# Building the attention mask tile by tile, and two edits at the third normalisation and at the last layer, in a stack of four graph layers

## The chip, the cores and the metric

One core of one Trainium2 chip runs the whole program. The metric is the device time of one execution in microseconds (us), the median of several executions. About 0.2% (1.2 us) is what a measurement of this kernel can tell from no change.

## What is computed

The input `x` has 384 rows (nodes) of 1024 features, with 6144 edges `src`, `dst`, an edge type of 0 to 4 and an edge weight. Four graph layers follow each other, all in float32, each of the form `x = x + layer(relu(layernorm(x)))`:

```
h = relu(layernorm(x))
x = x + attention(h)      # q, k, v through two matrices each, 16 heads of 64, scores + mask, softmax, wo
h = relu(layernorm(x))
x = x + gcn(h)            # (h W1) aggregated by 1/sqrt(degree), relu, W2, aggregated again
h = relu(layernorm(x))
x = x + sage(h)           # h W_self + mean_of_neighbours(h) W_neigh + b, twice, relu between
h = relu(layernorm(x))
x = x + h W.T + b3        # W: zeros [1024,1024] with edge_weight added at [src, dst]
```

The mask of the attention is a table of 384x384: minus infinity where there is no edge, else the softplus of the weight of the edge's type (the last edge of a cell decides), and on the diagonal that of type 3 where there is no edge.

## The kernel before

The 384 rows lie as `NT` = 3 tiles of 128 partitions, the 1024 features as 8 blocks of 128 or two halves of 512 (one half fills a bank of PSUM). Each float32 product is three matmuls of rounded parts (hi times hi, lo times hi, hi times lo; `mm3`, L1294 to L1296), so each operand is split: ScalarE writes the hi part, VectorE subtracts it and writes the lo part. Weights stream by DMA from SyncE's queue through a ring of four slots. Every engine has its own program, written out by hand, and waits on counting semaphores; there is no scheduler.

**The edges** are added to three tables in DRAM (`cells`, one for each chain `c`, `CHAINS` = 3), by 48 indirect DMAs from GpSimd (POOL, L487). The tables are then read back by POOL's own DMA queue into `cells_in[t]`, one buffer for each row tile `t`: table 0 with a plain copy (L503), tables 1 and 2 with adding copies (L500), each in three strips. A reading waits for the one before it on the same tile. Before, all three readings of tiles 0 and 1 come first, then all three of tile 2, and POOL waits in its queue for each. Each cell holds a coded type, a count and a sum of weights.

**The mask** is then made on POOL: for each tile the diagonal's contribution (`away`, L508 and L509), once the four type weights (`sp`, L512 and L513), and for each tile the decoding: a compare with 0 times a weight (L521), three times a compare (L523) and an addition (L524), a compare of the count (L525), a product (L526) and a sum (L527, which raises `mask_ready`). The word compared is first cut to its last two code bits by VectorE (DVE): `kinds(t)`, L980, which DVE runs in the fifth layer of products (L = 4, the values) behind its units 2, 4 and 7 (`TAKE_AT`); ScalarE (ACT) takes the counts and weights out of the cells at the same places (`take_cells`, L675 and L676). `link` after an instruction waits for its end on the same engine.

**The place where the mask is needed** is the last pair of column blocks of the sixth layer of products (L = 5, i = 3). DVE, after the lo parts of two weight units (L877), waits for `mask_ready` of all three tiles and for ACT's blocks, and then adds the mask to the first blocks of scores (`mask_block`, L996), with which the row maxima come. TensorE (PE) has score blocks (L1398) between the tiles of this pair; the block n waits until block n-2 has been read by DVE. After the mask POOL issues three adding DMAs of the row `bo` (L454) and scales the probabilities (L535).

**The third normalisation**: the second layer's last aggregation adds into `x_sb` in six blocks (L1184) with statistics (L881, L885). ACT normalises tiles 0 and 1 (L606), DVE tile 2 in one instruction of 1024 columns (L904, in `norm_tile`). PE turns the tiles into features by rows (`turn_second`, L1634): 8 blocks, with tile 2's part last, each raising `t_up`. ACT (`turn_hi`, L636) and DVE (`turn_lo`, L924) make the hi and lo parts of the 8 turned blocks, on which the first unit of W_self runs (`relu_unit`, L1294 to L1296, block by block as the lo parts come). After the 8 blocks, `norms_hi` (L629) and `norms_lo` (L910) make the hi and lo parts of the unturned tiles, in six pieces of 512 columns ordered by half, which `aggregate` (L1543) needs: its columns 0 to 3 need the three first halves (`n_lo`), 4 to 7 all six.

**The end**: for tile 2, DVE adds the last product of the third layer (L1242), the variance follows (L885), then ACT's root and DVE's reciprocal, and DVE normalises the 384 columns that the last layer reads in two slices (L1281). PE turns them (`turn_end`, L1707) and multiplies (`end_layer`, L1715 to L1719). POOL adds the row `b3` (`brow`) to each tile of `x_sb` in two parts, 384 columns (left) and 640 columns (right) (L573), for tile 2 after the second slice of L1281. DVE adds the product to the left part (`last_add`, L1265), and SyncE stores right and left parts (L394, L398).

## Time and profile before

| what | us |
|---|---|
| median of 3 executions | 609.64 (609.46 to 610.67) |
| the profiled execution | 615.38 |
| its span, first to last instruction | 613.5 |
| PE busy in the span | 584.6 (95%) |
| DVE / ACT / POOL busy | 404.5 / 271.2 / 224.9 |
| mean granted clock of TensorE | 0.993 of full speed |

The span is what all times of the rows are counted in; the execution's own time has 1.9 us around it. PE is busy in 95% of the span. The page's chain that ended last holds PE for 48% of the span, DMA for 16% and POOL for 16%: the latter two are the edges' tables and the mask.

### The profile page before, as it was taken

How to read it: one execution, taken by the hardware profiler on the slowest of the kernel's cores; microseconds unless marked ns; L12 is line 12 of the kernel's file. 1: busy time of each engine (PE TensorE's matmuls, PEld its weight loads, DVE VectorE, ACT ScalarE, POOL GpSimd, SP SyncE). 2: the span in 40 equal slices, each digit the busy share in tenths (PEclk: the TensorE clock that was granted, in tenths of full speed). 3: DMA queues.
4: the chain of work that ended last, by engine and by line, in shares of the span. 5: the costliest groups of instructions: out<-in, count | busy, mean ns of one | idle time of the engine just before them, and what ended most of it. 6: DMA issues, size and time to landing. Idle time of an engine off the chain costs nothing.

```text
span 613.5 us, 9472 instructions
## 1 busy us (share of the span) xinstructions
PE 584.6 (95%) x3486; PEld 543.0 (88%) x3486; DVE 404.5 (66%) x754; ACT 271.2 (44%) x452; POOL 224.9 (37%) x256
## 2 busy tenths in 40 slices
PE   3999999999999969999999999999979999999995
PEld 3999999999999958778999999888779999888885
DVE  6999986766776737998887644432786332525454
ACT  5422244333353427999335644422354333424211
POOL 6957888876359994666101000000020000000013
PEclk9999999999999998999999999999999999999999
DMA  9997575679995645002347344544152344553002
GB/s 238 291 337 144 106 139 119 124 178 233 242 201 137 106 77 104 2 1 35 74 107 164 103 112 154 173 127 136 37 103 75 109 125 138 158 177 113 1 22 81
DMA packets 109228, 78.24 MB, mean 128 GB/s; under 512 B 46713, under 2 KB 101860, under 8 KB 109184
## 3 DMA queue, kind: packets, MB, share of 16 engines
q1 hardware_dynamic: 95872, 62.21, 37.9%
q0 software_dynamic: 13104, 15.42, 13.8%
q8 instruction: 26, 0.43, 0.3%
q14 instruction: 18, 0.15, 0.1%
q10 hardware_dynamic: 208, 0.03, 0.0%
HBM read 70.68 MB, written 6.96 MB: 127 GB/s over the span
## 4 chain that ended last, share of the span: by engine, by line
PE 48%; DMA 16%; POOL 16%; DVE 8%; issue 6%; ACT 4%; SPq 1%; POOLq 0%; DVEq 0%; ACTq 0%
PE ps L1294 14%; PE ps L1296 14%; PE ps L1295 14%; DMA cells<-rows,place 8%; POOL cells L487 4%; DMA cells_own<-cells 3%; POOL tmp L523 3%; DMA tmp<-cells 3%; POOL cells L439 2%; DMA cells<-d_act 2%; ACT b_hi L710 2%; DVE b_lo L1008 2%; POOL tmp L524 1%; PE ps L1543 1%; PE ps L1558 1%
## 5 line engine op out<-in xcount | busy, mean ns | idle before, releaser
L1294 PE MATMUL ps<-a_hi,ring_hi 128*128 128x384 f32 (+1 forms) x352 | 118.6, 337 | 0.9 <-DVE a_lo L924 0.5
L1296 PE MATMUL ps<-a_lo,ring_hi 128*128 128x384 f32 (+1 forms) x352 | 117.8, 335 | 0.0
L1295 PE MATMUL ps<-a_hi,ring_lo 128*128 128x384 f32 (+1 forms) x352 | 117.8, 335 | 0.0
L875 DVE TENSOR_TENSOR ring_lo<-raw,ring_hi 128x1024 fp32r<-128x1024 f32 (+2 forms) x56 | 67.3, 1219 | 54.6 <-ACT ring_hi L585 54.4
L487 POOL DMA_INDIRECT cells<-rows,place x48 | 74.5, 1552 | 23.9 <-issue 11.3
L585 ACT ACTIVATE ring_hi<-raw 128x1024 fp32r<-128x1024 f32 (+2 forms) x56 | 57.5, 1047 | 57.7 <-PE ps L1296 57.7
L868 DVE STREAM_TRANSPOSE ps<-raw 128x1024 f32<-128x1024 f32 x56 | 70.0, 1251 | 1.1 <-DMA raw<-in_L_gnn_wq_dram 0.9
L877 DVE TENSOR_TENSOR ring_lo<-ps,ring_hi 128x1024 fp32r<-128x1024 f32 x56 | 67.4, 1205 | 4.4 <-ACT ring_hi L590 4.2
L1294 PEld LDWEIGHTS ps<-a_hi,ring_hi 128*128 128x128 f32 (+1 forms) x352 | 65.9, 187 | 1.6 <-DVE ring_lo L877 0.7
L1295 PE MATMUL ps<-ring_hi,d_act 128*128 128x512 f32 (+2 forms) x172 | 66.2, 385 | 0.0
L1295 PEld LDWEIGHTS ps<-a_hi,ring_lo 128*128 128x128 f32 (+1 forms) x352 | 65.9, 187 | 0.1
L1296 PEld LDWEIGHTS ps<-a_lo,ring_hi 128*128 128x128 f32 (+1 forms) x352 | 65.9, 187 | 0.1
L1294 PE MATMUL ps<-b_hi,ring_hi 128*128 128x384 f32 x192 | 64.8, 338 | 0.0
L1296 PE MATMUL ps<-b_lo,ring_hi 128*128 128x384 f32 x192 | 64.2, 335 | 0.0
L1295 PE MATMUL ps<-b_hi,ring_lo 128*128 128x384 f32 x192 | 64.2, 334 | 0.0
L590 ACT ACTIVATE ring_hi<-ps 128x1024 fp32r<-128x1024 f32 x56 | 56.9, 1021 | 15.2 <-DVE ps L868 12.1
L573 POOL TENSOR_TENSOR x_sb<-x_sb,mask 128x384 f32<-128x384 f32 (+1 forms) x6 | 7.6, 1286 | 149.4 <-ACT tmp L842 146.0
L1294 PE MATMUL ps<-ring_hi,c_act 128*128 128x256 f32 (+2 forms) x168 | 55.7, 332 | 0.0
L1296 PE MATMUL ps<-ring_lo,c_act 128*128 128x256 f32 (+2 forms) x168 | 55.2, 329 | 0.0
L567 POOL TENSOR_TENSOR adj<-adj,ident 128x128 fp32r<-128x128 f32 x3 | 1.3, 448 | 111.7 <-PE ps L1613 111.7
L690 ACT ACTIVATE b_hi<-ps,bias 128x384 fp32r<-128x384 f32 (+1 forms) x24 | 13.9, 581 | 57.0 <-PE ps L1296 57.0
L785 ACT ACTIVATE tmp<-ps,bias 128x384 f32<-128x384 f32 (+1 forms) x20 | 11.6, 581 | 61.3 <-PE ps L1296 61.3
(245 smaller groups left out, 1284.8 us busy)
## 6 DMA issues: line engine op xcount, KB each, us to landing
raw<-in_L_gnn_W_dram SPq DMA_DIRECT2D x22, 512.0 KB, 3.7
raw<-in_L_gnn_W_self_dram SPq DMA_DIRECT2D x16, 512.0 KB, 4.4
raw<-in_L_gnn_W_neigh_dram SPq DMA_DIRECT2D x16, 512.0 KB, 4.0
cells<-d_act POOLq DMA_DIRECT2D x24, 192.0 KB, 7.5
raw<-in_L_gnn_wq_dram SPq DMA_DIRECT2D x32, 128.0 KB, 5.7
raw<-in_L_gnn_wiq_dram SPq DMA_DIRECT2D x32, 128.0 KB, 7.4
raw<-in_L_gnn_wk_dram SPq DMA_DIRECT2D x32, 128.0 KB, 2.8
raw<-in_L_gnn_wik_dram SPq DMA_DIRECT2D x32, 128.0 KB, 2.9
```

Source lines behind the costliest of these rows:

```text
L439: eng.dma_start(table[:, m], as32(blank[:, m])).then_inc(blanked[c], 16)
L487: eng.indirect_dma_start(cells[c][:, :], bass.IndirectOffsetOnAxis(place[:, g:g + 1], 0), rows[:, g, :], None, bounds_check=N * N + P - 1, ...
L523: link(eng.tensor_scalar(t3, kind, float(c << 23), sp[:, 3, c - 1:c], ALU.is_equal, ALU.mult))
L585: eng.activation(d, r, ACT.Copy).then_inc(w_hi, 1)
L590: eng.activation(ring_hi[:, s, :], flipped(s if bank is None else bank), ACT.Copy).then_inc(w_hi, 1)
L690: eng.activation(LAYER_OUT[L][0][:, bass.ds(o, 1), :], src_, ACT.Identity, bias=bias[:, row]).then_inc(acc_hi, 1)
L868: eng.transpose(to, raw[:, s, :].rearrange("p (b k r) -> p k b r", b=QUADS, r=QW)).then_inc(turned_up, 1)
L875: eng.tensor_tensor(d, r, as32(h), ALU.subtract).then_inc(w_lo, 1)
L877: eng.tensor_tensor(ring_lo[:, s, :], flipped(s if bank is None else bank), as32(ring_hi[:, s, :]), ALU.subtract).then_inc(w_lo, 1)
L1294: eng.matmul(out_, l[0], r[0], start=first, stop=False)
L1295: eng.matmul(out_, l[1], r[0], start=False, stop=False)
L1296: return eng.matmul(out_, l[0], r[1], start=False, stop=last)
```

## The change

It has four edits. (1) The tables are read tile by tile through a function `read_table(c, t)`. Tiles 0 and 1 are read as before, then table 0 of tile 2; the type weights and the three `away` tiles come in front of table 1 of tile 2; table 2 of tile 2 is issued after the first compare and addition of tile 0's decoding. The compare with 0 (L521) moves from POOL to DVE, into `kinds(t)`, which now has two instructions, a `link` between them, and a wait for POOL's type weights (`sp_up`). The result goes to a buffer for each tile (`kind_0`). (2) DVE normalises tile 2 of the third normalisation in two halves, PE waits for each half, and the hi and lo pieces are laid around the turned blocks: on ACT the two pieces of tile 0 ahead of the 8 blocks, on DVE the first piece of tile 0 ahead and the first halves of tiles 1 and 2 directly behind them. (3) At the end POOL adds `brow` to the right part of tile 2 as soon as the variance is there (`var_up`), and to the left part after the second slice. (4) SyncE stores the right part of tile 2 ahead of the left part of tile 1.

```diff
--- before.py
+++ after.py
@@ -130,8 +130,8 @@
         code = [wedge[:, 2, P + j * G:P + (j + 1) * G] for j in range(2)]
         blank = d_act[:, 0:(N * N + P) // P * CELL]
         cells_in = [tmp[:, 0:CELL * N], tmp[:, CELL * N:2 * CELL * N], cells_own[:, 0:CELL * N]]
-        mask_tmp = [tmp[:, 2 * CELL * N:2 * CELL * N + N], tmp[:, 2 * CELL * N + N:2 * CELL * N + 2 * N],
-                    cells_own[:, CELL * N:CELL * N + N]]
+        kind_0 = [tmp[:, 2 * CELL * N:2 * CELL * N + N], cells_own[:, CELL * N:CELL * N + N], row_isd[:, :]]
+        mask_tmp = tmp[:, 2 * CELL * N + N:2 * CELL * N + 2 * N]
         brow = mask[:, :, :].rearrange("p t n -> p (t n)")[:, 0:F]
 
         QUADS = 4
@@ -167,11 +167,11 @@
             c = h % AHEAD * NT
             return buf[:, c:c + NT] if t is None else buf[:, c + t:c + t + 1]
 
-        def wait_normed(eng, n, t):
+        def wait_normed(eng, n, t, half=HALF - 1):
             if t < NORM_ACT[n]:
                 eng.wait_ge(normed_act, sum(NORM_ACT[:n]) + t + 1)
             else:
-                eng.wait_ge(normed_dve, n * NT - sum(NORM_ACT[:n + 1]) + t + 1)
+                eng.wait_ge(normed_dve, n * NT - sum(NORM_ACT[:n + 1]) + t + 1 + (n == 3 or n == 2 and half))
 
         def normed(n, t):
             return tmp_n[:, t, :].rearrange("p (k a r) -> p a k r", a=QUADS, r=QW) if n == 0 else tmp_n[:, t, :]
@@ -248,6 +248,7 @@
         blanked = [sem(f"blanked{c}") for c in range(CHAINS)]
         added = [sem(f"added{c}") for c in range(CHAINS)]
         cells_read = [sem(f"cells_read{t}") for t in range(NT)]
+        sp_up = sem("sp_up")
         kind_up = sem("kind_up")
         adj_raw = sem("adj_raw")
         adj_ready = sem("adj_ready")
@@ -390,7 +391,7 @@
             for k in range(KT):
                 load_rows(wself1, k, U_S1 + k)
             def store_right(t):
-                eng.wait_ge(xb_ready, 2 * t + 2)
+                eng.wait_ge(xb_ready, 2 * t + 2 if t < NT - 1 else 2 * t + 1)
                 eng.dma_start(out[t * P:(t + 1) * P, N:F], x_sb[:, t, N:F]).then_inc(out_done, 16)
 
             def store_left(t):
@@ -400,8 +401,8 @@
             store_right(0)
             store_right(1)
             store_left(0)
+            store_right(2)
             store_left(1)
-            store_right(2)
             store_left(2)
             eng.wait_ge(out_done, 2 * 16 * NT)
 
@@ -489,39 +490,43 @@
                                        compute_op=ALU.add).then_inc(added[c], 16)
             tables = [d[0:N * N, :].rearrange("(t p m) a -> t p (m a)", p=P, m=N) for d in cells]
             strips = [slice(j * CELL * P, (j + 1) * CELL * P) for j in range(STRIPS)]
-            for tiles in ((0, 1), (2,)):
-                for c in range(CHAINS):
-                    eng.wait_ge(added[c], 16 * (G // CHAINS))
-                    for t in tiles:
-                        if c:
-                            eng.wait_ge(cells_read[t], 16 * STRIPS * c)
-                        for m in strips:
-                            if c:
-                                eng.dma_start(cells_in[t][:, m], tables[c][t][:, m],
-                                              accum_op=ALU.add).then_inc(cells_read[t], 16)
-                            else:
-                                eng.dma_start(cells_in[t][:, m], tables[c][t][:, m]).then_inc(cells_read[t], 16)
+            def read_table(c, t):
+                eng.wait_ge(added[c], 16 * (G // CHAINS))
+                if c:
+                    eng.wait_ge(cells_read[t], 16 * STRIPS * c)
+                for m in strips:
+                    if c:
+                        eng.dma_start(cells_in[t][:, m], tables[c][t][:, m],
+                                      accum_op=ALU.add).then_inc(cells_read[t], 16)
+                    else:
+                        eng.dma_start(cells_in[t][:, m], tables[c][t][:, m]).then_inc(cells_read[t], 16)
+
+            for c in range(CHAINS):
+                read_table(c, 0)
+                read_table(c, 1)
+            read_table(0, 2)
+
+            eng.wait_ge(soft_step, 3)
+            link(eng.tensor_tensor(sp[:, 3, :], sp[:, 3, :], sp[:, 2, :], ALU.add))
+            eng.tensor_scalar(sp[:, 3, :], sp[:, 3, :], 1.0 / SCALE, None, ALU.mult).then_inc(sp_up, 1)
 
             eng.wait_ge(ids_flat, 1)
             for t in range(NT):
                 away = mask[:, t, :]
                 link(eng.tensor_scalar(away, iota[:, :], -float(t * P), part[:, 0:1], ALU.add, ALU.is_equal))
                 link(eng.tensor_scalar(away, away, -1.0, -FAR, ALU.add, ALU.mult))
-
-            eng.wait_ge(soft_step, 3)
-            link(eng.tensor_tensor(sp[:, 3, :], sp[:, 3, :], sp[:, 2, :], ALU.add))
-            link(eng.tensor_scalar(sp[:, 3, :], sp[:, 3, :], 1.0 / SCALE, None, ALU.mult))
+            read_table(1, 2)
 
             for t in range(NT):
-                eng.wait_ge(cells_read[t], 16 * STRIPS * CHAINS)
                 cell = cells_in[t].rearrange("p (m a) -> p m a", a=CELL)
-                away, (t2, t3) = mask[:, t, :], mask_tmp[:2]
+                away, t2, t3 = mask[:, t, :], kind_0[t], mask_tmp
                 eng.wait_ge(kind_up, t + 1)
                 kind = cell[:, :, 0].bitcast(I32)
-                link(eng.tensor_scalar(t2, kind, 0.0, sp[:, 3, ETYPES - 1:ETYPES], ALU.is_equal, ALU.mult))
                 for c in range(1, ETYPES):
                     link(eng.tensor_scalar(t3, kind, float(c << 23), sp[:, 3, c - 1:c], ALU.is_equal, ALU.mult))
                     link(eng.tensor_tensor(t2, t2, t3, ALU.add))
+                    if t == 0 and c == 1:
+                        read_table(2, 2)
                 link(eng.tensor_scalar(t3, cell[:, :, 1], 0.0, None, ALU.is_equal))
                 link(eng.tensor_tensor(away, away, t3, ALU.mult))
                 eng.tensor_tensor(away, away, t2, ALU.add).then_inc(mask_ready, 1)
@@ -567,10 +572,15 @@
                 eng.tensor_tensor(d, as32(d), ident[:, :], ALU.subtract).then_inc(adj_ready, 1)
             add_row(2, sb1)
             eng.wait_ge(brow_in, 16)
-            for t in range(NT):
-                wait_normed(eng, 3, t if t < NT - 1 else NT)
+            for t in range(NT - 1):
+                wait_normed(eng, 3, t)
                 for c in (slice(0, N), slice(N, F)):
                     eng.tensor_tensor(x_sb[:, t, c], x_sb[:, t, c], brow[:, c], ALU.add).then_inc(xb_ready, 1)
+            t, left, right = NT - 1, slice(0, N), slice(N, F)
+            eng.wait_ge(var_up, 4 * NT)
+            eng.tensor_tensor(x_sb[:, t, right], x_sb[:, t, right], brow[:, right], ALU.add).then_inc(xb_ready, 1)
+            wait_normed(eng, 3, NT)
+            eng.tensor_tensor(x_sb[:, t, left], x_sb[:, t, left], brow[:, left], ALU.add).then_inc(xb_ready, 1)
 
 
         @block.scalar
@@ -623,10 +633,10 @@
                             eng.wait_ge(var_up, NT + t + 2)
                             eng.activation(rstd[:, t + 1:t + 2], mv[:, t + 1, 1:2], ACT.Sqrt, bias=eps[:, 0:1]).then_inc(std_up, 1)
 
-            def norms_hi(n, dst):
-                for t, c in PARTS:
-                    wait_normed(eng, n, t)
-                    eng.activation(dst[0][:, t, c], tmp_n[:, t, c], ACT.Relu).then_inc(n_hi, 1)
+            def third_hi(t, half):
+                c = slice(half * BANK, (half + 1) * BANK)
+                wait_normed(eng, 2, t, half)
+                eng.activation(c_n[0][:, t, c], tmp_n[:, t, c], ACT.Relu).then_inc(n_hi, 1)
 
             def turn_hi(n, tiles, dst):
                 banks = TURN_BANKS[n // KT]
@@ -817,8 +827,12 @@
             rows_hi(0, U_S0 - 1, b_n, True)
 
             norms(2)
+            third_hi(0, 0)
+            third_hi(0, 1)
             turn_hi(KT, range(KT), a_t)
-            norms_hi(2, c_n)
+            for half in range(HALF):
+                third_hi(1, half)
+                third_hi(2, half)
             aggregated_hi(KT, b_t)
             for o in range(KT):
                 hi_of_unit(U_S0 + 2 * o + 2, (2 * o + 2) % SLOTS)
@@ -904,11 +918,11 @@
                 eng.tensor_scalar(normed(n, t), x_cols(n, t), mv[:, t, 0:1], rstd[:, t:t + 1],
                                   ALU.subtract, ALU.mult).then_inc(normed_dve, 1)
 
-            def norms_lo(n, dst):
-                for j, (t, c) in enumerate(PARTS):
-                    eng.wait_ge(n_hi, (n - 1) * len(PARTS) + j + 1)
-                    eng.scalar_tensor_tensor(dst[1][:, t, c], tmp_n[:, t, c], 0.0, as32(dst[0][:, t, c]), ALU.max,
-                                             ALU.subtract).then_inc(n_lo, 1)
+            def third_lo(j, t, half):
+                c = slice(half * BANK, (half + 1) * BANK)
+                eng.wait_ge(n_hi, len(PARTS) + j + 1)
+                eng.scalar_tensor_tensor(c_n[1][:, t, c], tmp_n[:, t, c], 0.0, as32(c_n[0][:, t, c]), ALU.max,
+                                         ALU.subtract).then_inc(n_lo, 1)
 
             def first_tile_lo(t, dst):
                 for half in range(HALF):
@@ -977,7 +991,10 @@
             def kinds(t):
                 eng.wait_ge(cells_read[t], 16 * STRIPS * CHAINS)
                 kind = cells_in[t].rearrange("p (m a) -> p m a", a=CELL)[:, :, 0].bitcast(I32)
-                eng.tensor_scalar(kind, kind, (ETYPES - 1) << 23, None, ALU.bitwise_and).then_inc(kind_up, 1)
+                link(eng.tensor_scalar(kind, kind, (ETYPES - 1) << 23, None, ALU.bitwise_and))
+                eng.wait_ge(sp_up, 1)
+                eng.tensor_scalar(kind_0[t], kind, 0.0, sp[:, 3, ETYPES - 1:ETYPES], ALU.is_equal,
+                                  ALU.mult).then_inc(kind_up, 1)
 
             def turned_out(L, u, o, s):
                 eng.wait_ge(acc_hi, u + 1)
@@ -1196,9 +1213,19 @@
                     variance(t, NT * (HALF + PAIRS) + b + 1)
                 if b == 4:
                     coefs(2, 1)
-            norm_tile(2, 2)
+            coefs(2, 2)
+            eng.wait_ge(coef_up, 3 * NT)
+            for half in range(HALF):
+                c = slice(half * BANK, (half + 1) * BANK)
+                eng.tensor_scalar(tmp_n[:, 2, c], x_sb[:, 2, c], mv[:, 2, 0:1], rstd[:, 2:3], ALU.subtract,
+                                  ALU.mult).then_inc(normed_dve, 1)
+            third_lo(0, 0, 0)
             turn_lo(KT, range(KT), a_t)
-            norms_lo(2, c_n)
+            third_lo(2, 1, 0)
+            third_lo(3, 2, 0)
+            third_lo(1, 0, 1)
+            third_lo(4, 1, 1)
+            third_lo(5, 2, 1)
             aggregated_lo(KT, row_inv, b_t)
             for o in range(KT):
                 lo_of_unit(U_S0 + 2 * o + 2, (2 * o + 2) % SLOTS)
@@ -1260,7 +1287,7 @@
                                          ALU.max, ALU.subtract).then_inc(t_lo, 1)
 
             def last_add(t):
-                eng.wait_ge(xb_ready, 2 * t + 1)
+                eng.wait_ge(xb_ready, 2 * t + 1 if t < NT - 1 else 2 * t + 2)
                 eng.wait_ge(f_up, t + 1)
                 eng.tensor_tensor(x_sb[:, t, 0:N], ps[:, LAST_OUT[t], 0:N], x_sb[:, t, 0:N],
                                   ALU.add).then_inc(x4_ready, 1)
@@ -1641,8 +1668,8 @@
                 for k in range(KT - 2, KT):
                     for t in range(NT - 1):
                         turned(k, t)
-                wait_normed(eng, 2, NT - 1)
                 for k in range(KT):
+                    wait_normed(eng, 2, NT - 1, k // (KT // HALF))
                     turned(k, NT - 1).then_inc(t_up, 1)
 
             turn_second()
```

## Rows read from the trace of the kernel before

**Rows 1.** DVE's timeline: start us, us, engine, line, operation [idle before it, releaser]

```profile
218.08 2.35 DVE L877 TENSOR_TENSOR ring_lo<-ps,ring_hi 128x1024 fp32r<-128x1024 f32 x2 [0.49 <-ACT ring_hi L590]
228.86 0.56 DVE L996 CUSTOM_DVE_ANT_0 tmp<-ps,mask 128x384 f32<-128x384 f32 x1 [8.43 <-POOL mask L527]
```

**Rows 2.** PE's timeline, around the wait for the mask

```profile
223.95 0.28 PE L1295 MATMUL ps<-ring_hi,b_lo 128*128 128x256 f32 x1
224.07 0.28 PE L1296 MATMUL ps<-ring_lo,b_hi 128*128 128x256 f32 x1
229.96 2.29 PE L1398 MATMUL ps<-d_act,c_act 64*128 64x384 f32 x12 [5.61 <-DVE nmx L996]
...
236.84 1.32 PE L1398 MATMUL ps<-d_act,c_act 64*128 64x384 f32 x12
```

**Rows 3.** A stretch's us; busy PE, PEld, DVE, ACT, POOL; granted clock, DMA share, GB/s

```profile
230.00:235.00 5.00, 5.00 (x25) 4.43 (x26) 3.68 (x15) 3.64 (x13) 3.48 (x5) 0.50 0.93 170
```

**Rows 4.** POOL's timeline, readings of the tables and the mask

```profile
153.54 2.64 POOL L503 DMA_DIRECT2D cells_own<-cells  x3
166.11 2.67 POOL L500 DMA_DIRECT2D cells_own<-cells  x3 [9.92 <-DMA cells_own<-cells]
175.33 2.61 POOL L500 DMA_DIRECT2D cells_own<-cells  x3 [6.55 <-DMA cells_own<-cells]
...
185.47 1.78 POOL L521 TENSOR_SCALAR tmp<-tmp,sp 128x384 f32<-128x384 int32 x1
187.34 1.77 POOL L523 TENSOR_SCALAR tmp<-tmp,sp 128x384 f32<-128x384 int32 x1
...
190.31 1.79 POOL L523 TENSOR_SCALAR tmp<-tmp,sp 128x384 f32<-128x384 int32 x1
...
199.94 1.78 POOL L521 TENSOR_SCALAR tmp<-tmp,sp 128x384 f32<-128x384 int32 x1
```

**Rows 5.** DVE's timeline, units 2 and 7 of the values

```profile
170.19 0.43 DVE L980 TENSOR_SCALAR tmp<-tmp 128x384 int32<-128x384 int32 x1
...
190.45 0.62 DVE L986 SCALAR_TENSOR_TENSOR b_lo<-ps,bias,b_hi 128x384 fp32r<-128x384 f32 x1 [1.26 <-ACT b_hi L690]
190.99 0.42 DVE L980 TENSOR_SCALAR cells_own<-cells_own 128x384 int32<-128x384 int32 x1
```

**Rows 6.** The adding copies of the tables (L500), issue to landing

```profile
DMA to landing us min/median/max: 4.9/7.0/9.3
```

**Rows 7.** PE's timeline, third normalisation

```profile
450.59 0.41 PE L1294 MATMUL ps<-a_hi,ring_hi 128*128 128x384 f32 x1 [0.50 <-DVE a_lo L924]
...
455.65 8.85 PE L1543 MATMUL ps<-adj,c_act 128*128 128x384 f32 x48 [0.62 <-DVE c_act L910]
```

**Rows 8.** DVE's timeline, third normalisation

```profile
448.13 0.81 DVE L904 TENSOR_SCALAR tmp<-x_sb,mv,rstd 128x1024 f32<-128x1024 f32 x1
449.89 3.81 DVE L924 SCALAR_TENSOR_TENSOR a_lo<-ps,a_hi 128x384 fp32r<-128x384 f32 x8 [0.95 <-ACT a_hi L636]
453.62 3.69 DVE L910 SCALAR_TENSOR_TENSOR c_act<-tmp,c_act 128x512 fp32r<-128x512 f32 x6
```

**Rows 9.** DVE's timeline, tile 2 at the end

```profile
603.02 0.26 DVE L885 BATCH_NORM_AGGREGATE mv<-stats 128x2 f32<-128x24 f32 x1
...
603.85 0.67 DVE L1281 TENSOR_SCALAR tmp<-x_sb,mv,rstd 128x128 f32<-128x128 f32 x2
```

**Rows 10.** PE's timeline, the last turning

```profile
605.02 0.49 PE L1707 MATMUL ps<-ident,tmp 128*128 128x128 f32 x3
```

**Rows 11.** POOL's additions at the end, by shape: xcount, busy us, mean ns, idle before

```profile
L573 POOL TENSOR_TENSOR x_sb<-x_sb,mask 128x640 f32<-128x640 f32 x3 | 4.7, 1564 | 0.0
```

**Rows 12.** POOL's timeline at the start, two casts

```profile
3.69 0.51 POOL L424 CAST iota<-iota_i 128x384 f32<-128x384 int32 x1
...
9.70 0.85 POOL L428 CAST wedge<-mask 48x384 f32<-48x384 int32 x1 [2.46 <-DMA wedge<-in_edge_weight_dram]
```

**Rows 13.** DVE's timeline at the start, its normalisation of a tile

```profile
9.37 0.81 DVE L904 TENSOR_SCALAR tmp<-x_sb,mv,rstd 128x1024 f32<-128x1024 f32 x1
```

## The prediction

> **What bounds the kernel now.** I read the page first: PE is busy for 584.6 of 613.5 us, so a change tells only where PE waits. Then I read the list of waits. Apart from the start, its longest entry for PE is one at the mask. I went to the engines' timelines there. DVE has finished its weight parts at 218.08 + 2.35 = 220.43 and then stands still for 8.43 us, released by POOL's last instruction of the mask; its first use of the mask starts at 228.86, so the mask is complete at about 228.7 [rows 1]. PE has work of its own for a while: its last product before the gap starts at 224.07 and ends at 224.35, and it goes on at 229.96, after 5.61 us, 1.25 us behind the mask [rows 2]. Behind the gap the granted clock is 0.50, the 1.2 GHz level, in the whole stretch of 230 to 235 [rows 3]; it had been 1.00 before the idle time.
>
> POOL's timeline says why the mask is late. Table 0 of tile 2 is issued at 153.54, and POOL then sits 9.92 and 6.55 us in its queue for landings, with all mask work behind them. The diagonals and weights take from 177.94 to 185.47, and each tile's decoding 199.94 - 185.47 = 14.47 us [rows 4]. Tile 0's cells were fit to be used at 170.19, where DVE cuts them [rows 5]: 15 us unused.
>
> The other places are smaller: 0.50 and 0.62 us of PE at the third normalisation [rows 7], and the end, where PE turns at 605.02 [rows 10].
>
> **The change part by part.** *Mask.* The diagonals and weights move into the wait behind table 0 of tile 2. They need 7.5 us (185.47 - 177.94), POOL is free at 156.2 and finishes at 163.7; the next issue is released at 166.1 as before [rows 4], so they cost nothing. DVE's new compare has the shape of its cut, 0.43 us [rows 5]; with the wait between them I take 0.55 us more for each tile, bounded by 0.43 and, if it ran as slowly as the same compare on POOL, 1.87 (187.34 - 185.47) [rows 4]. It stands ahead of a transposing, but DVE idles 1.26 us in such a unit [rows 5], so three times 0.55 are hidden; at the upper bound some 0.6 us of delay would go into weight parts that are made two units ahead. Tile 0 is then decoded from about 171.3. A tile costs 14.47 - 1.87 = 12.6 us. After the first compare and addition (190.31 - 187.34 = 2.97 us) POOL is at 174.3 and waits for the landing that releases table 2 at 175.33; its three issues end at 177.94, and the other 9.6 us of tile 0 at 187.6. Tile 1 ends at 200.2; tile 2, whose cut comes at 190.99 [rows 5], at 212.8. The mask is 16 us earlier and has 7.6 us to spare before DVE's 220.43.
>
> So DVE doesn't wait, and PE gets score blocks in time for 224.35. The gain on PE is 5.61 us of idle and what the low clock cost: from 229.96 to 236.84 it ran 12 score products, which take 1.32 us at the full clock, and 24 products at a pace of 0.12 (224.07 - 223.95), 2.88 us: 4.2 instead of 6.88 [rows 2]. That is 2.7 us. Together 8.3, nearly DVE's 8.43. PE's idle starts later than DVE's wait, and the low clock makes up for it. Is something else late next? The row sums and the scaling on POOL hang on the same blocks and come earlier with them; POOL has issued `bo` long before. The attention behind it moves as a whole. Table 2's issue in the middle of the decoding costs nothing as long as it lands by 190.99. Bounds of this part: 0 (below, first rival) and 8.4.
>
> *Third normalisation.* DVE's instruction of 0.81 us [rows 8] becomes two. Half of it is 0.41; the two slices at the end, of 128 and 256 columns, take 0.67 together [rows 9], so a half of 512 lies between 0.41 and 0.67. I take 0.54 for the nearer size: the first half is there 0.27 us earlier, and PE's turning and the first turned block with it. The second half is ready before PE has turned four blocks. DVE's first piece, 3.69 / 6 = 0.62 us, fills the 0.95 us in front of the turned blocks [rows 8]. These start at 449.62 and end at 453.35; the pieces of tiles 1 and 2 then end at 454.58. Before, the third piece ended at 453.62 + 1.85 = 455.47 and PE began the aggregation 0.18 behind it [rows 7, 8]. Now the pieces allow 454.76, and PE's 24 products, begun 0.27 earlier, end at 454.76 too instead of 455.03. Gain 0.9 us. ACT has two pieces more ahead of its first turned block; if they end too late, 0.3 is lost, so the bounds are 0.3 and 0.95. The later halves are hidden behind PE's first four columns, over 4 us of the 8.85 [rows 7].
>
> *End.* The store's new place costs nothing: the last store waits for the last product, not for the right part. POOL's addition to the right part takes 1.56 us [rows 11] and now starts with the variance, which ends at 603.02 + 0.26 = 603.28 [rows 9]; with the passing on of the signal I take 603.35, and it lasts to 604.9, across DVE's slices of 603.85 to 604.52 [rows 9], on which PE's turning depends. Before, it began behind them. Do the two hinder each other? A cast of 384 columns on POOL takes 0.51 us, but the one at 9.70 took 0.85 and ended at 10.55 [rows 12], while DVE's normalisation of the same kind as the slices ran to 10.18 [rows 13]. It looks as if POOL stood still under it, and an exclusion can as well hit the one that comes second. If DVE waits until 604.9, the slices come 1.05 us late, the second to 605.6, and PE, which turned from 605.02 [rows 10] in a row, gets the second part about 0.4 us late. The bounds are 0 and 0.6; I take 0.4 lost. A gain there is excluded, as the last product hangs on PE.
>
> The Trainium skill, "SBUF — State Buffer", section "Who interferes with whom", says that a VectorE `tensor_scalar` in its two-port mode and a GpSimd instruction exclude each other, whichever came first holding the ports for its whole duration. By that rule the sum is the one below; without it, it would be 0.4 us lower. The cast's row agrees with it in the opposite order.
>
> **Sum:** -8.3 - 0.9 + 0.4 = -8.8. The profiled execution took 615.38 us (span 613.5 and 1.9 around it) and would take 606.6. It stands 5.7 us above the median of 609.64, which goes to **600.8 us**.
>
> **The rivals.**
> 1. *The timed runs wait less than the profile.* The 5.7 us between them must lie somewhere. If they lie in POOL's chain ahead of the mask, the timed runs have the mask up to 5.7 us earlier, and PE's gap is 5.61. A half of it there leaves 2.8 us of gap and maybe no low clock: 606.3; all of it leaves 0.5 in sum: 609.1. For it: that chain is made of DMAs and queue waits. Against: nothing in the trace says that they are slower when profiled. Middle 605.
> 2. *A wait behind it takes part of the gain.* The scaling on POOL, or ACT's exponentials, holds PE before the first turned probabilities, so that only the idle of 5.6 is won: -5.6 - 0.5, 603.5. For it: the attention leaves PE little slack. Against: all of them started 8.4 us late only because of the mask.
> 3. *The mask stays last.* DVE's new compare or POOL's issues run so slowly that it ends after 220.43 by several us. It would need over 7.6 us more; up to 3 us of such excess PE covers. Some 605.
> 4. *Slower.* Table 2 of tile 2 is now issued amid POOL's computation, and table 1 after a wait. If POOL's own work holds back the copying, tile 2's cells land after DVE's cut at 190.99, and DVE stands in its queue ahead of the transposings of the next weights, with PE behind it. The issues end at 177.94 and the copies took at most 9.3 us [rows 6], so they land by 187 if they go as now. Each us beyond about 194 (3 us of cover by PE) is a us for PE. It becomes slower than before when they land after 203, 25 us behind the issue; at 206 it is 613. Before, these same copies went beside POOL's diagonals and landed in time, which speaks against it.
> That the change doesn't do what it says is excluded by the order of the queues, apart from rival 3.
>
> **How the numbers follow.** My forecast has a chance of 0.62, with a range of its own of 599.4 to 602.2 (bounds of the normalisation and the end, and 0.5 for the measurement). Rival 1 has 0.20, of which 0.04 falls within 0.2%, 608.4 to 610.9; rival 2 has 0.08; rival 3 has 0.05, of which 0.01 is no change; rival 4 has 0.05. 0.2% is what a measurement can tell here. Faster: 0.62 + 0.16 + 0.08 + 0.04 = 0.90; same 0.05; slower 0.05. The range from 599.4 to 606.8 takes in the forecast, rival 2, and most of rivals 1 and 3, and leaves out some 0.14.
>
> **What would show it.** Right: DVE's wait for L527 is gone, and L527's last instance ends near 213; PE's gap at 224 is gone and the clock stays at 1.00 there; the aggregation (L1543) follows the products without a gap, 0.9 us earlier against the last block of the second layer; DVE's two slices lie right behind POOL's addition of 640 columns. Wrong: a wait of DVE for POOL or for the tables in the values' layer, a new wait of PE in front of L1410 near 230, slices that run inside POOL's addition, or a median that moves by much less than the profile.

## The result, and the profile after

| what | before | changed |
|---|---|---|
| median of the same comparison, us | 612.69 (609.46 to 614.70, 10 executions) | 606.70 (605.61 to 608.08, 10) |
| profiled execution, us | 615.38 | 607.16 |
| its span, us | 613.5 | 605.3 |
| mean granted clock | 0.993 | 0.998 |

The ratio of the times is 0.9913, with a 95% interval of 0.9889 to 0.9936: faster by 0.9%, some 5.3 us. The forecast was 600.8 us, with a range from 599.4 to 606.8. The measured median lies 5.9 us above the forecast, at the very upper end of the range. The profiled execution was forecast at 606.6 and took 607.16. Both readings are explained below. One execution of the kernel before, 618.45 us in the comparison of `e9` to `e11`, fell in a slower state (mean granted clock 0.989) and is left out of the ratios.

First the mask. DVE's timeline of the changed kernel, around its first use of the mask (columns: start, us, engine, line, operation, what is written from what, count; in brackets idle time before it and its releaser):

```profile
218.77 0.42 DVE L1122 TENSOR_TENSOR a_lo<-ps,a_lo 128x256 fp32r<-128x256 f32 x1 [1.60 <-ACT a_lo L708]
219.69 2.36 DVE L891 TENSOR_TENSOR ring_lo<-ps,ring_hi 128x1024 fp32r<-128x1024 f32 x2 [0.49 <-ACT ring_hi L600]
222.10 0.56 DVE L1013 CUSTOM_DVE_ANT_0 tmp<-ps,mask 128x384 f32<-128x384 f32 x1
```

The wait of 8.43 us [rows 1] is gone: the use at 222.10 (third line) has no bracket. POOL's timeline says how early the mask is now:

```profile
155.43 1.19 POOL L510 TENSOR_TENSOR sp<-sp 128x4 f32<-128x4 f32 x1
...
165.18 2.77 POOL L499 DMA_DIRECT2D cells_own<-cells  x3 [1.36 <-DMA cells_own<-cells]
172.85 1.77 POOL L526 TENSOR_SCALAR tmp<-tmp,sp 128x384 f32<-128x384 int32 x1 [4.89 <-DVE tmp L996]
174.71 1.01 POOL L527 TENSOR_TENSOR tmp<-tmp 128x384 f32<-128x384 f32 x1
176.02 2.74 POOL L499 DMA_DIRECT2D cells_own<-cells  x3 [0.30 <-POOL tmp L527]
...
212.82 1.02 POOL L532 TENSOR_TENSOR mask<-mask,row_isd 128x384 f32<-128x384 f32 x1
```

The weights and diagonals run from 155.43 inside the wait for table 0, and the last sum ends at 213.84; 212.8 was forecast. Before, POOL only reached the diagonals at 177.94 [rows 4]. The decoding of tile 0 now begins at 172.85 and is released by DVE's compare for that tile (L996 in its bracket), no longer by POOL's queue. DVE's two instructions of `kinds` for tile 0 are

```profile
171.80 0.42 DVE L994 TENSOR_SCALAR tmp<-tmp 128x384 int32<-128x384 int32 x1
172.26 0.48 DVE L996 TENSOR_SCALAR tmp<-tmp,sp 128x384 f32<-128x384 int32 x1
```

so the new compare takes 0.48 us (0.60 for tile 2, at 193.05). PE's timeline shows what stood at the gap of 5.61 us [rows 2]:

```profile
225.67 0.28 PE L1323 MATMUL ps<-ring_lo,b_hi 128*128 128x256 f32 x1
225.88 1.32 PE L1425 MATMUL ps<-d_act,c_act 64*128 64x384 f32 x12
227.12 0.39 PE L1321 MATMUL ps<-ring_hi,b_hi 128*128 128x256 f32 x1
```

There is no bracket, and the 12 score products take 1.32 us. The windows of the same place (columns: the stretch, its length, busy time of PE, PE's weight loads, DVE, ACT and POOL with the number of instructions, granted clock, DMA share, GB/s) have the clock at 1.00, the 2.4 GHz level, where it had been 0.50 [rows 3]:

```profile
225.00:230.00 5.00, 5.00 (x44) 4.62 (x43) 2.49 (x10) 2.89 (x9) 1.55 (x3) 1.00 1.08 170
230.00:235.00 5.00, 4.61 (x42) 3.62 (x41) 4.06 (x14) 4.27 (x12) 1.94 (x5) 1.00 0.28 42
```

The third normalisation, on DVE:

```profile
441.50 1.00 DVE L1220 TENSOR_SCALAR tmp<-x_sb,mv,rstd 128x512 f32<-128x512 f32 x2
442.41 0.69 DVE L924 SCALAR_TENSOR_TENSOR c_act<-tmp,c_act 128x512 fp32r<-128x512 f32 x1
443.01 3.80 DVE L938 SCALAR_TENSOR_TENSOR a_lo<-ps,a_hi 128x384 fp32r<-128x384 f32 x8
446.73 3.09 DVE L924 SCALAR_TENSOR_TENSOR c_act<-tmp,c_act 128x512 fp32r<-128x512 f32 x5
```

and on PE:

```profile
443.71 0.41 PE L1321 MATMUL ps<-a_hi,ring_hi 128*128 128x384 f32 x1 [0.50 <-DVE a_lo L938]
...
447.80 0.34 PE L1323 MATMUL ps<-a_lo,ring_hi 128*128 128x384 f32 x1
448.16 4.14 PE L1570 MATMUL ps<-adj,c_act 128*128 128x384 f32 x21
```

The 0.50 us ahead of the products stayed, the 0.62 us ahead of the aggregation [rows 7] are gone. The end, on DVE and on POOL:

```profile
595.54 0.26 DVE L899 BATCH_NORM_AGGREGATE mv<-stats 128x2 f32<-128x24 f32 x1
596.16 0.16 DVE L905 RECIPROCAL rstd<-rstd 128x1 f32<-128x1 f32 x1 [0.36 <-ACT rstd L853]
596.36 1.49 DVE L1308 TENSOR_SCALAR tmp<-x_sb,mv,rstd 128x128 f32<-128x128 f32 x2
...
600.30 0.56 DVE L1292 TENSOR_TENSOR x_sb<-ps,x_sb 128x384 f32<-128x384 f32 x1 [0.77 <-PE ps L1746]
```

```profile
595.88 1.56 POOL L581 TENSOR_TENSOR x_sb<-x_sb,mask 128x640 f32<-128x640 f32 x1 [2.16 <-DVE mv L899]
597.92 1.00 POOL L583 TENSOR_TENSOR x_sb<-x_sb,mask 128x384 f32<-128x384 f32 x1 [0.48 <-DVE tmp L1308]
```

The slices start 0.48 us behind POOL's addition and take 1.49 us instead of 0.67 [rows 9].

**Where the 8.2 us between the two profiled executions lie.** I cut both at the same instructions and took differences:

| stretch | before | after | difference | forecast |
|---|---|---|---|---|
| start to DVE's last lo part of the values | 190.45 | 192.06 | +1.6 | 0 |
| from there to PE's first turned probabilities | 47.64 | 39.39 | -8.25 | -8.3 |
| second layer's last row parts on DVE to the aggregation | 21.90 | 21.05 | -0.85 | -0.9 |
| last variance to DVE's last addition | 4.58 | 4.76 | +0.18 | +0.4 |
| behind DVE's last addition | 5.9 | 5.0 | -0.9 | 0 |

The three terms of the sum agree with this pair to 0.2 us. Two stretches that the sum put at nothing moved as well, 1.6 us at the start and 0.9 at the end, and for the greater part they cancel. That the profiled execution came out within 0.6 us of its forecast is therefore partly luck. The missing 5.9 us of the median are in none of these rows; they are in the step from this one execution to the median. Most of the experiments are about that step.

**The 0.9 us at the end** belong to edits 3 and 4, and they come from POOL. POOL's last two additions before the change were

```profile
604.59 2.52 POOL L573 TENSOR_TENSOR x_sb<-x_sb,mask 128x384 f32<-128x384 f32 x2 [3.39 <-DVE tmp L1281]
```

They end at 607.11, 4.09 us behind the start of the last variance. In the changed kernel POOL's last addition ends at 598.92, only 3.38 us behind it, because the 640 columns are already done. The execution ends 6.39 us behind POOL's last addition before, and 6.38 us after. What ends last on any engine, but for semaphore events, is POOL's DRAIN, the instruction with which its program closes (`kernel.py` L52), at 613.3 and at 605.1, 0.2 us ahead of the end of the span. In all 17 profiles of this study the end lies 6.36 to 6.46 us behind POOL's last addition, while it lies 4.99 to 5.94 us behind the start of DVE's. So the end hangs on POOL and not on PE's last product: from the start of the last variance to the end it is 10.48 us before and 9.76 after, 0.7 us less (the 0.9 less the 0.18 by which DVE's last addition comes later). What fills the 6.4 us behind POOL's addition, no run shows.

### The profile page after: what moved, and what is told of

Same layout as the page of the kernel before. It is cut to its first block, busy times and chain, and to the rows that moved or that the text cites. A ratio compares the mean times of both kernels' runs of the same rounds, so it can differ in the third digit from the quotient of the medians.

```text
span 605.3 us, 9476 instructions
## 1 busy us (share of the span) xinstructions
PE 582.6 (96%) x3486; PEld 540.9 (89%) x3486; DVE 407.0 (67%) x758; ACT 271.5 (45%) x452; POOL 220.1 (36%) x253
## 4 chain that ended last, share of the span: by engine, by line
PE 82%; DVE 8%; ACT 5%; issue 2%; DMA 1%; SPq 0%; DVEq 0%; ACTq 0%
PE ps L1321 25%; PE ps L1322 25%; PE ps L1323 25%; ACT b_hi L720 2%; DVE b_lo L1025 2%; PE ps L1570 1%; PE ps L1585 1%; DMA x_sb<-in_x_dram 1%; DVE stats L895 1%; PE ps L1360 1%; PE ps L1640 1%; DVE x_sb L1201 1%; DVE ring_lo L891 1%; ACT tmp L713 1%; DVE b_lo L1192 1%
## 5 line engine op out<-in xcount | busy, mean ns | idle before, releaser
L578 POOL TENSOR_TENSOR x_sb<-x_sb,mask 128x384 f32<-128x384 f32 (+1 forms) x4 | 5.1, 1287 | 145.0 <-ACT tmp L856 145.0
```

## The experiments

My theory after the result (A): DVE's wait for the mask has no fixed length, since it is the difference of two chains that don't depend on each other. In the profiled execution it was long, in many timed ones short, and the sum priced the long one. Rivals: (B) the wait is lengthened by profiling alone; (C) the change itself makes something late elsewhere, such as the 1.6 us at the start. For the end: (D) POOL's addition hinders DVE's slices, against chance.

**One edit at a time.** `e1` has the first edit alone, `e2` the second, `e3` the third and fourth, `e4` the first two. The diffs are the parts of the diff ahead; the core of each:

```diff
 e1, e4
+                    if t == 0 and c == 1:
+                        read_table(2, 2)
 e2, e4
+            third_lo(0, 0, 0)
             turn_lo(KT, range(KT), a_t)
-            norms_lo(2, c_n)
 e3
+            eng.wait_ge(var_up, 4 * NT)
+            eng.tensor_tensor(x_sb[:, t, right], x_sb[:, t, right], brow[:, right], ALU.add).then_inc(xb_ready, 1)
```

> The kernel before with the mask edit alone. Theory A (DVE's stall behind the mask is the gain, and its length differs from execution to execution because POOL's chain of DMAs does): the profile shows no wait of DVE on L532, PE runs on at 1.00 past 224, and the stretch from the values' layer to the first turned probabilities is 8.2 us shorter than in the profile of before; the timed ratio gives what of it the timed executions really had, 3 to 8 us, and the spread of the times is smaller than that of the kernel before, which shares the run. Theory B (the profiled execution overstates the stall because the profile slows it): the same profile, but the timed gain is the same small figure in every comparison, and the spread of before isn't wider.

> The kernel before with the edit of the third normalisation alone. Theory: 0.85 us between the second layer's last block and the aggregation, nothing elsewhere, so -0.85 us (0.14%), too small to tell from no change in the times, but plain in the profile (DVE from its normalisation to the start of L1570's counterpart). Rival: ACT's two early pieces hold back the turned blocks, and under 0.4 us is left.

> The kernel before with the two edits at the end alone. Theory (POOL's addition of 640 columns and DVE's two normalising slices exclude each other): the slices take about 1.5 us instead of 0.67, the last product starts 0.2 us later, the time is 0.2 us longer, which only the profile can show. Rival (only a coincidence of the one profile): the slices take 0.67 us here.

> The changed kernel with the end as before. Theory: DVE's two slices take 0.67 us again, and the stretch from the variance of tile 2 to the last addition is 0.18 us shorter than in the changed kernel; the time is that of the changed kernel or 0.2 us less. Rival: the end's edit saves something in the stores' tail (the profile of the changed kernel had 0.9 us less behind the last addition), then this kernel has that 0.9 us more.

All four were compared with the kernel before at 612.13 (608.38 to 615.36, 35 executions):

| kernel | median | ratio (95%) | DVE's wait on the mask | values to turned probabilities | row parts to aggregation | slices | variance to DVE's last addition | variance to the end |
|---|---|---|---|---|---|---|---|---|
| `e1` | 608.98 | 0.9962 (0.9939 to 0.9984) | none | 39.38 | 21.89 | 0.67 | 4.61 | 10.55 |
| `e2` | 611.87 | 1.0004 (0.9976 to 1.0032) | 7.10 | 45.89 | 21.05 | 0.67 | 4.60 | 10.46 |
| `e3` | 612.12 | 1.0001 (0.9969 to 1.0033) | 6.46 | 44.55 | 21.90 | 1.49 | 4.78 | 9.78 |
| `e4` | 607.99 | 0.9949 (0.9926 to 0.9972) | none | 39.38 | 21.05 | 0.67 | 4.58 | 10.52 |

Each local effect belongs to its own edit and adds to the others: the wait goes only with edit 1, 0.85 us at the normalisation only with edit 2, 1.49 us for the slices only with edit 3, and the shorter end, 9.78 us instead of 10.5, only with edits 3 and 4. The rival in the expectation to `e4` came true: without these two edits the stretch behind DVE's last addition is 5.94 us again, where the changed kernel has 5.00. Edits 3 and 4 were not run apart from each other. But edit 1 alone gave 2.3 us in the times (by the ratio) and not 8.3. The waits of `e2` and `e3`, in which nothing of the mask is touched, were 7.10 and 6.46 us against 8.43: A's variation, in a first form. The gains of edits 2 and 3, 0.85 and 0.7 us, are under what the times can tell here, as the intervals reach 1.4 to 2.0 us to either side; only the traces separate them.

**The kernel before, once more, and with a semaphore that nobody uses.** `e5` is the kernel before with no edit; `e6`:

```diff
         cells_read = [sem(f"cells_read{t}") for t in range(NT)]
+        sp_up = sem("sp_up")
         kind_up = sem("kind_up")
```

> The kernel before, unchanged, for another profile. Theory A (the mask's stall has no fixed length: start of PE and POOL's chain drift against each other): DVE's wait on L527 is other than 8.43 us, by up to some us, and the span follows it. Theory C (the mask edit itself makes the first row tile land late): the load of tile 2 of x makes no wait here, PE's second turning starts near 10.4 and the first unit of the values ends near 161.4, as in the three profiles without the mask edit. If it starts at 12 or later here, C falls.

> The kernel before with one more semaphore declared and not used, in the place of the mask edit's. Theory C1 (the late start comes with the numbering or layout that a further semaphore brings): PE's second turning starts at 12.0 to 12.8 as in the three profiles with the mask edit. If chance or the longer program does it: 10.4 here.

`e5` took 608.54 us with a span of 606.7, `e6` 615.28 with 613.4. DVE's timeline of `e5`:

```profile
219.46 2.36 DVE L877 TENSOR_TENSOR ring_lo<-ps,ring_hi 128x1024 fp32r<-128x1024 f32 x2 [0.49 <-ACT ring_hi L590]
223.97 0.56 DVE L996 CUSTOM_DVE_ANT_0 tmp<-ps,mask 128x384 f32<-128x384 f32 x1 [2.15 <-POOL mask L527]
```

PE's of `e5`:

```profile
225.44 0.28 PE L1296 MATMUL ps<-ring_lo,b_hi 128*128 128x256 f32 x1
225.65 1.32 PE L1398 MATMUL ps<-d_act,c_act 64*128 64x384 f32 x12
```

The same program, profiled too, waited 2.15 us and not 8.43, and PE lost nothing: no gap ahead of the 12 products, clock 1.00 all through, and 39.39 us from the values to the turned probabilities, just what the changed kernel has. B falls: this execution was profiled as the first was. In this execution edit 1 has nothing to win. Of the 6.28 us by which its wait is shorter, 4.9 come from POOL, whose mask ended at 223.83 and not at 228.71, and 1.4 from DVE, which was done with its weight parts at 221.82 and not at 220.43. `e6` waited 7.75 us, and the stretch took 46.82. With `e2`, `e3` and the first one there are five profiled executions without edit 1, and waits of 2.15, 6.46, 7.10, 7.75 and 8.43 us. What they cost, the stretch less 39.39, is 0, 5.2, 6.5, 7.4 and 8.25 us. The mask ended at 223.83 in `e5`, and at 227.42 to 228.75 in the four others; POOL's last indirect DMA began at 126.97 in `e5`, and at 128.95 to 130.46 in the others. So POOL's chain alone moves by nearly 5 us from one execution to the next, up to 3.5 of them ahead of the tables' readings.

C asks for the late start in kernels that hold edit 1, and in them alone. The second group of turnings of PE, which follows the normalisation of tile 2 of `x`, began at 10.42 (before), 10.50 (`e2`), 10.40 (`e3`), 11.01 (`e5`) and 10.37 (`e6`) without it, and at 12.03 (changed), 12.44 (`e1`) and 12.82 (`e4`) with it. That looked like C, and was followed up in the next kernels.

**The changed kernel again, and its mask made later.** `e7` has no further edit. `e8` and `e9` repeat tile 2's compare of the count, which writes the same values, 5 and 10 times:

```diff
+                for _ in range(10 if t == NT - 1 else 0):
+                    link(eng.tensor_scalar(t3, cell[:, :, 1], 0.0, None, ALU.is_equal))
                 link(eng.tensor_scalar(t3, cell[:, :, 1], 0.0, None, ALU.is_equal))
```

> The changed kernel again, beside the others on the same chip. Theory A and C: its profile has PE's second turning at 12 or later again (C) or anywhere from 10.4 to 12.8 (chance). Its median is 0.2 us above or equal to that of the kernel with the mask and the normalisation's edits alone (607.99), by the slices held up at the end; 607.4 to 608.4. Against before: ratio 0.991 to 0.995.

> The changed kernel with tile 2's compare of the count repeated five times more on POOL, 5 x 1.46 = 7.3 us. Theory (7.6 us of spare time ahead of DVE's need, 8.3 in the profile of the changed kernel): the mask ends near 221.2 and the time doesn't change, in all executions; within 0.5 us of the changed kernel. Rival (in timed executions POOL's chain is later or PE's line earlier, so that the spare time is often used up): the median rises by 1 us and more and the spread grows.

> The changed kernel with tile 2's compare of the count repeated ten times more, 10 x 1.46 = 14.6 us: the mask is as late as in the kernel before on the average, with the edits of the normalisation and the end kept. Theory A (the mask's lateness and nothing else makes the times and their spread): the times go back to those of the kernel before less 0.7 us, some near 609 with the full clock, others at 612 to 615 with a mean clock of 0.991 to 0.995; median 610 to 613. In the profile, DVE's wait is 5 to 8 us and the stretch from the last unit of the values to the first turned probabilities follows the earlier five profiles: no cost at a wait of 2.2 us, 5.2 us at 6.5, 8.3 at 8.4. Rival: part of the change's gain comes from elsewhere (the copies, POOL's order), then the times stay at 609 or below with such a wait.

| kernel | median | kernel before in the same comparison | ratio (95%) | mask ends | DVE's wait | values to turned probabilities |
|---|---|---|---|---|---|---|
| `e7` | 607.17 (605.56 to 608.82) | 610.38 (608.59 to 617.61) | 0.9935 (0.9911 to 0.9960) | 212.90 | none | 39.40 |
| `e8` | 607.49 (605.99 to 608.72) | 610.38 | 0.9938 (0.9912 to 0.9964) | 221.60 | none | 39.40 |
| `e9` | 612.92 (612.21 to 614.01) | 613.92 (609.01 to 618.45) | 0.9997 (0.9975 to 1.0019) | 228.96 | 6.41 | 45.46 |

A delay of 7.3 us is free: the mask of `e8` ends 1.0 us ahead of its first use at 222.61. Twice as much brings the wait back, and with it the time of the kernel before, though all four edits are in. But the times of `e9` lie close together, from 612.21 to 614.01, and none is near 609, as its expectation had it. The traces give a reason: in all ten kernels with edit 1 the decoding is released by DVE's compare for tile 0, between 171.6 and 173.9, so the mask and its use hang on the same chain. Of the eight such profiles without added compares, seven have the mask complete 8.3 to 8.4 us ahead of its use, and `e1` 7.3 us. So edit 1 makes the mask early, and it also takes the variation of POOL's DMAs out of the time. PE's timeline of `e9`:

```profile
226.32 0.28 PE L1325 MATMUL ps<-ring_lo,b_hi 128*128 128x256 f32 x1
230.20 2.29 PE L1427 MATMUL ps<-d_act,c_act 64*128 64x384 f32 x12 [3.60 <-DVE nmx L1015]
232.42 0.58 PE L1323 MATMUL ps<-ring_hi,b_hi 128*128 128x256 f32 x1
```

A wait of 6.41 us on DVE is a gap of 3.60 us on PE: the first 2.8 us are covered by PE's products, as 8.43 - 5.61 = 2.8 were in the profile of before. The rest of its price of 6.07 us, 2.5, goes with the low clock behind it: the 12 products take 2.29 us instead of 1.32, and the clock stays low until after 234 (the windows stand in the last section).

`e7` began its second group of turnings at 11.02, with edit 1 in it, like `e5` without (11.01); `e8` and `e9` at 12.56 and 12.66. The added semaphore alone (`e6`, 10.37) makes nothing late.

**The right part in two.** At the end, POOL's early addition is cut to 256 columns, which fit between the variance and the slices; the other 384 of the right part come behind the slices:

```diff
-            eng.tensor_tensor(x_sb[:, t, right], x_sb[:, t, right], brow[:, right], ALU.add).then_inc(xb_ready, 1)
+            eng.tensor_tensor(x_sb[:, t, 2 * N:F], x_sb[:, t, 2 * N:F], brow[:, 2 * N:F], ALU.add)
             wait_normed(eng, 3, NT)
+            eng.tensor_tensor(x_sb[:, t, N:2 * N], x_sb[:, t, N:2 * N], brow[:, N:2 * N], ALU.add).then_inc(xb_ready, 1)
```

> The changed kernel with POOL's addition of 640 columns in two: 384 columns as early as now, 256 behind DVE's slices. Theory (exclusion by whoever came first): DVE's slices begin when the 384 columns end, about 1.0 us behind the variance's signal, so they end some 0.5 us earlier than in the changed kernel, at or just before the time when PE is free; of the 0.18 us lost at the end nearly all comes back. Rival: the slices take 1.49 us whatever POOL's addition has. The times are those of the changed kernel, within 0.3 us.

The expectation names the wrong width for the early part: the code adds 256 columns early and 384 late, and it is by that that the result is read. POOL's and DVE's timelines of `e10`:

```profile
596.98 0.74 POOL L581 TENSOR_TENSOR x_sb<-x_sb,mask 128x256 f32<-128x256 f32 x1 [2.16 <-DVE mv L900]
598.21 1.01 POOL L583 TENSOR_TENSOR x_sb<-x_sb,mask 128x384 f32<-128x384 f32 x1 [0.50 <-DVE tmp L1309]
599.17 1.02 POOL L584 TENSOR_TENSOR x_sb<-x_sb,mask 128x384 f32<-128x384 f32 x1
```

```profile
597.46 0.67 DVE L1309 TENSOR_SCALAR tmp<-x_sb,mv,rstd 128x128 f32<-128x128 f32 x2
```

The slices take 0.67 us again, and from the variance to DVE's last addition it is 4.59 us instead of 4.76. But the execution ends no earlier. POOL's own last addition now ends 3.56 us behind the start of the variance instead of 3.38, and the end comes 9.97 us behind it (9.92 in `e11`), where the eight profiles with the undivided addition have 9.76 to 9.86. DVE gained, POOL lost, and the end went with POOL: this is what decides on which of the two it hangs. The slices begin 0.26 us before POOL's nominal end of 597.72 and aren't held at all. Median 606.41 (606.09 to 608.42, 6 executions), ratio 0.9896 (0.9857 to 0.9936), with the kernel before at 613.92. It was the lowest median of all, but the executions of the changed kernel go down as far (605.5 to 608.8 over three comparisons), and a difference of 0.2 us is nothing that the times could show.

**The weights' loads behind tile 1's.** On top of `e10`, SyncE waits for the second tile of `x` instead of the first before it issues the weights, to see whether the late start comes from loads that share the way:

```diff
-            eng.wait_ge(x_in[0], 16)
+            eng.wait_ge(x_in[1], 16)
```

> The kernel of the split addition with SyncE waiting for tile 1 of x, not tile 0, before it issues the first weights. It aims at what is left of the spread, the start of PE's line (10.4 to 12.8 us in nine profiles), which the load of tile 2 of x sets. If the weights' packets hold up tile 2: PE's second turning comes at 10.5 in every profile, the median falls by 0.5 to 1 us. Rival: the weights are then late by as much as tile 2 was, no gain, or up to 1 us slower.

606.93 (606.1 to 607.6, 7 executions), ratio 0.9903 (0.9868 to 0.9938), second group of turnings at 10.73, the earliest of the kernels with edit 1. One profile can't tell that from chance, so the edit was made on the changed kernel too.

**Both questions of the start once more.** `e12` has edits 2, 3 and 4 and not the first; `e13` is the changed kernel; `e14` is the changed kernel with the one line of `e11`; `e15` is the kernel before.

> Edits 2, 3 and 4 without the first. Theory A (the wait varies between executions, the start is chance): DVE waits for the mask, somewhere from 2 to 8.5 us, the median is within 0.3% of the kernel before, the normalisation's stretch is 21.05 and the two slices take 1.49. PE's second group of turnings begins anywhere from 10.4 to 12.8 us. Theory C in its weak form (kernels with the first edit start later on average: six of eight began at 12.0 to 12.8, none of five without it): it begins by 11.1.

> The changed kernel with no further edit, a third time. Both theories: no wait on the mask, about 606 to 608 us, ratio about 0.99. Theory A leaves the start of PE's second group of turnings open from 10.4 to 12.8; weak C has it at 12 or later more likely than not (one of the two so far).

> The changed kernel, with SyncE issuing the first weights behind the landing of the second tile of x instead of the first. If loads that share the way with tile 2 of x make its landing late, the second group of turnings begins by 11.0, and as nothing behind absorbs a start any more, the median falls by about 1 us (0.998 to 0.9985 of the changed kernel in the same comparison) with a narrower spread. If the lateness has another cause, the start is anywhere from 10.4 to 12.8 and the median stays within 0.3 us.

> The kernel before with no edit, once more. Theory A: a wait of DVE on the mask between 2 and 8.5 us, the stretch from the values to the turned probabilities at 39.4 plus nothing for a short wait and up to 8.3 for the longest. Weak C: PE's second group of turnings begins by 11.1; chance alone: anywhere from 10.4 to 12.8.

The kernel before, in this comparison: 609.80 (608.51 to 613.17, 27 executions).

| kernel | median | ratio (95%) | turnings begin | DVE's wait | values to turned probabilities |
|---|---|---|---|---|---|
| `e12` | 607.76 (606.98 to 612.22) | 0.9976 (0.9953 to 0.9998) | 11.71 | 2.61 | 39.67 |
| `e13` | 607.35 (605.51 to 607.98) | 0.9943 (0.9924 to 0.9962) | 11.52 | none | 39.38 |
| `e14` | 606.89 (606.29 to 607.59) | 0.9947 (0.9929 to 0.9965) | 11.17 | none | 39.38 |
| `e15` | 612.32 (one) | | 11.85 | 4.68 | 43.13 |

Both kernels without edit 1 began later here than both with it, and outside the 11.1 that C asked for: C falls as a rule without exception. Over all, seven profiles without the edit began at 10.37 to 11.85 (10.9 on average) and ten with it at 10.73 to 12.82 (11.9). If the seventeen starts are dealt out at random, a difference of averages as large as this one comes up in 1.3% of the cases, so a tendency is likely, though the question was raised by the first of these same profiles. No instruction of edit 1 runs before 150 us, and no trace shows how it could delay a load at 8 us; the cause stays open. `e14` is 0.46 us below `e13` with a narrower spread, but its start isn't by 11.0 and the intervals cover each other: no gain shown, and what delays the load of tile 2 stays open too.

`e12` holds none of edit 1 and waited 2.61 us in its profiled execution, at a price of 0.3. Its median lies only 0.4 us above that of `e13`, which has the edit; but one of its ten executions took 612.22, and by the ratios, 0.9976 against 0.9943, the edit is worth 2.0 us in this comparison. The ratio of `e12` is 1.5 us below the kernel before (0.1 to 2.9), as 0.85 and 0.7 together would be.

## Why the prediction missed, point by point

- **The mechanism of edit 1: right, in the execution it was read from.** The mask was ready at 213.84 (212.8 forecast), DVE's wait for L527, PE's gap and the low clock went, and nothing came next: table 2 of tile 2 was issued at 176.02 and DVE cut tile 2 at 192.60 without waiting. DVE's compare was hidden. Rivals 2, 3 and 4 didn't happen; `e9` shows that rival 3's place exists, from some 8 us of delay on (222.10 - 213.84).
- **The failing step: "It stands 5.7 us above the median of 609.64, which goes to 600.8".** The size of the mask term, 8.3, was that of one execution and was taken off a median to which other executions belong. In the comparison the changed kernel came out 5.3 us faster, where 8.8 were forecast. The mask term is 8.25 for a wait of 8.43, and 0 for one of 2.15. The execution with the short wait took 608.54, next to the median of 609.64; the one with the longest took 615.38. So the 5.7 us between profile and median were probably in good part the very wait that edit 1 removes; subtracting the full 8.3 from the median then took off a wait that the three executions behind it for the most part didn't have. The changed kernel has no such wait, so its profile (607.16) and its median (606.70) lie together, near the 606.6 that the sum gave before it was carried over. A rougher sum: seven profiles without edit 1 paid 0, 0.3, 3.7, 5.2, 6.5, 7.4 and 8.25 us, 4.5 on average, for waits of 2.15, 2.61, 4.68, 6.46, 7.10, 7.75 and 8.43; 4.5 + 0.85 + 0.7 = 6.0, less the 1.0 us by which the kernels with edit 1 started later on average, is 5.0. The three comparisons of the changed kernel gave, by ratio, 5.3 (3.9 to 6.8), 4.0 (2.4 to 5.4) and 3.5 us (2.3 to 4.6), and `e4` with edits 1 and 2 3.1. That the profiles stand for the other timed executions isn't shown: only profiled ones say how long they waited.
- **Rival 1 named this, for half the right reason.** It had 0.20, and a time of 605. The extra wait isn't one of profiling, as `e5` shows; the times of the kernel before themselves spread from 608.4 to 617.6 in the comparisons of `e1` to `e4` and of `e5` to `e8`. Of these 58 executions, 17 had a mean granted clock of 0.998 or more and averaged 609.9 us, 29 had 0.995 or less and averaged 613.2. The changed kernel's lie between 605.5 and 608.8. But three of the 29 took only 608.4 to 609.7, so the mean clock doesn't sort them cleanly. The median of 609.64 came from three executions, and these were three of the four fastest of the ten in the comparison; the comparisons gave 609.8 to 613.9 for the same kernel. 3.05 of the 5.9 us vanish if the 8.8 are taken from 612.69; the other 2.8 remain as the overpriced wait.
- **Edit 2: right**, 0.85 us (0.9 forecast), in all kernels with it. DVE's two halves take 1.00 us, 0.5 each, where 0.54 was taken.
- **Edits 3 and 4: a second step failed, "A gain there is excluded, as the last product hangs on PE".** The forecast was a loss of 0.4 us; the traces show a gain of 0.7. The loss was looked for in the right place, and DVE's last addition does come 0.18 us later, but the execution doesn't end with it. It ends with POOL, 6.4 us behind its last addition, and edit 3 brings that addition forward (3.4 us behind the variance instead of 4.1). The term left out the path that ends last. The exclusion itself is shown: 1.49 us in all eight profiles with the addition of 640 columns ahead of them (the changed kernel, `e3`, `e7`, `e8`, `e9`, `e12`, `e13` and `e14`), and 0.67 us in all without it (the kernel before, `e1`, `e2`, `e4`, `e5`, `e6`, `e10`, `e11`, `e15`). The slices ended at 597.85, which is 0.41 us behind POOL's 597.44, though they need 0.67: the hold was lifted some 0.26 us before POOL's nominal end. By the Trainium skill, "SBUF — State Buffer", section "Who interferes with whom", the one that comes first holds the ports for its whole duration; the order with POOL first agrees with the trace, apart from these 0.26 us.
- **What was not forecast: the start.** Tile 2 of `x` was normalised at 10.99 in the profile after, at 9.37 before [rows 13]; the 1.6 us ran on to the end. In the kernel before a late start only shortens the wait for the mask; in the changed one nothing absorbs it. Five profiles show it (`e7`, `e14`, `e13`, the changed kernel and `e8`, all with the same end): PE's second group of turnings began at 11.02, 11.17, 11.52, 12.03 and 12.56, and the spans were 604.5, 605.2, 605.5, 605.3 and 605.8, so that the rest of the execution was the same within 0.8 us. What sets the start was not found.

## What to carry to other kernels

A wait at which two long chains of their own meet has no one length: profile the kernel several times before pricing its removal, and price it in the execution, not against a median from other executions. A gap between the profile and the median is a warning that the profile may hold an extreme of the very thing to be removed, and a median of three can be as far off as the profile. Such a wait costs only what exceeds the follower's own work (here 2.8 us of PE), plus the low clock behind it; and whatever it used to absorb, such as a late start, counts in full once it is gone. At the end of a kernel, look which engine's last instruction the end follows from profile to profile: here it was GpSimd's, and an addition moved ahead on GpSimd gained 0.7 us though it held up VectorE's short normalisation (1.49 us instead of 0.67) on what had been taken for the last path.
